# One kernel, a macaron block (feed-forward, attention, feed-forward): attention's steps placed by a table, and rope's crossed halves copied by ScalarE and multiplied on GpSimd

## The diff under test

- Attention's steps get their places from a table, PLACES, with an entry for each step. Two groups' maxima lie one unit later (MAX_LATER).
- Rope: VectorE keeps the cosine product. ScalarE copies the two crossed halves out of PSUM, GpSimd multiplies them by the sine in one operation and adds. The sine's signs move to the other half.
- Start of the first feed-forward: the transposes run tile by tile, each after its own normalised tile, into four banks; the first matmuls wait for each chunk of the LO part; GpSimd waits until all four tiles are normalised.
- End of the first feed-forward: the rows of the query, key and value weights are copied after tiles 5, 6, 8 and 9 (before: 7 to 10), all through the same two staging buffers. The last tile's sign, truncation and cast move into the opening, between the transposes of the next input. The memset of the output bank moves from "cut_aw" to "ak".
- The first weight tiles of the second feed-forward get other places.

```diff
@@ -140,11 +140,10 @@
...
-        (self.w_gu,), (self.w_qkv, self.stacks, self.parts), (_, self.raw_late) = space(
+        (self.w_gu,), (self.w_qkv, self.stacks, self.parts) = space(
...
-            [("qkv", w_qkv, F32R), ("stacks", [KROWS + 3, SLOTS, GH, 2, T], BF16), ("parts", [P, 2, 3, T], BF16)],
-            [("below", w_qkv, F32R), ("raw_qkv", [P, 2, 3 * C], F32)])
+            [("qkv", w_qkv, F32R), ("stacks", [KROWS + 3, SLOTS, GH, 2, T], BF16), ("parts", [P, 2, 3, T], BF16)])
...
@@ -191,14 +190,14 @@
...
-        if k < 2:
-            return self.staging[:, 3 * C * k:3 * C * (k + 1)]
-        return self.raw_late[:, k - 2, :]
+        return self.staging[:, 3 * C * (k % 2):3 * C * (k % 2 + 1)]
...
+CUT_QKV = 5, 6, 8, 9
+QKV_FREE = 4, 5, 6, 6
...
@@ -264,6 +263,11 @@
         early = self.second and isinstance(b, int) and b == 0 and j < EARLY_UPS
         return (5 if early else UP) + j % 2
+    def x_bank(self, b, k):
+
+        first = not self.second and isinstance(b, int) and b == 0
+        return DOWN + k if first else TR + k % 2
+
     def load_x(self, sp, b):
@@ -309,13 +313,26 @@
             last = pe.transpose(sh.ps[:, TR + k % 2, t * P:(t + 1) * P], sh.xa[:, t, k * P:(k + 1) * P], sh.ident[:, :])
         last.then_inc(sh.s_tr, 1)
+    def transpose_first(self, pe):
+
+        sh = self.sh
+        for t in range(NT):
+            pe.wait_ge(sh.s_norm, t + 1)
+            for k in range(NK):
+                last = pe.transpose(sh.ps[:, self.x_bank(0, k), t * P:(t + 1) * P], sh.xa[:, t, k * P:(k + 1) * P], sh.ident[:, :])
+                if t == NT - 1:
+                    last.then_inc(sh.s_tr, 1)
+
     def half_tile(self, pe, b, j, which, bank, free, done, cut):
         xT = self.sh.xT
         wait(pe, free, b * NJ + j - 1)
         pe.wait_ge(cut, j + 1)
         out = self.sh.ps[0:rows(j), bank, :]
+        start = not self.second and isinstance(b, int) and b == 0 and j == 0 and which == 0
         for k in range(NK):
+            if start:
+                pe.wait_ge(self.s_lo, k + 1)
             hi, lo = (self.columns(part, which, j, k) for part in range(2))
             pe.matmul(out, hi, xT[:, HI, k, :], start=(k == 0), stop=False)
             pe.matmul(out, hi, xT[:, LO, k, :], start=False, stop=False)
@@ -410,7 +427,7 @@
...
-        dve.tensor_tensor(sh.xT[:, LO, k, :], sh.ps[:, TR + k % 2, :], sh.xT[:, HI, k, :].bitcast(F32),
+        dve.tensor_tensor(sh.xT[:, LO, k, :], sh.ps[:, self.x_bank(b, k), :], sh.xT[:, HI, k, :].bitcast(F32),
...
@@ -493,10 +511,11 @@
...
-    def inner_dve(self, dve, b, start, ahead):
+    def inner_dve(self, dve, b, start, ahead, last=True):
...
-            self.truncate_inner(dve, b, j)
+            if last or j < NJ - 1:
+                self.truncate_inner(dve, b, j)
...
@@ -524,20 +543,65 @@
...
-QK_PLACES = (
-    ((((-5, 1), (-5, 2), (-5, 4), (-5, 5)), (-5, 6)), (((-5, 7), (-5, 8), (-5, 9), (-5, 10)), (-4, 0))),
...
+PLACES = (
+    ("load", 9, {(): (-9, 5)}),
...
+    ("xt", 7, {(0,): (-6, 0), (1,): (-6, 3), (2,): (-6, 9), (3,): (-6, 10)}),
...
+    ("qk", 6, {(0, 0, 0): (-6, 10), (0, 0, 1): (-5, 2), (0, 0, 2): (-5, 4), (0, 0, 3): (-5, 4), (0, 1, 0): (-5, 7),
...
+    ("turn", 7, {(0, 0, 0): (-5, 3), (0, 0, 1): (-5, 7), (0, 0, 2): (-5, 7), (0, 1, 0): (-5, 9), (0, 1, 1): (-5, 9),
...
+    ("sum", 8, {(0, 0): (-5, 6), (0, 1): (-4, 7), (1, 0): (-3, 3), (1, 1): (-2, 5), (2, 0): (-1, 3), (2, 1): (-1, 10),
...
+    ("hi", 8, {(0,): (-4, 9), (1,): (-2, 9), (2,): (0, 9), (3,): (2, 9)}),
...
+    ("stack", 0, {(0,): (-3, 3), (1,): (-2, 1), (2,): (-1, 2), (3,): (1, 0), (4,): (1, 7), (5,): (1, 9), (6,): (3, 3),
...
+    ("neg", 8, {(0,): (-2, 10), (1,): (0, 0), (2,): (0, 10), (3,): (2, 2), (4,): (3, 1), (5,): (4, 0), (6,): (5, 0),
...
+    ("toprow", 9, {(0,): (-1, 5), (1,): (1, 4), (2,): (1, 4), (3,): (2, 9), (4,): (3, 4), (5,): (4, 7), (6,): (5, 8),
...
-V_PLACES = (
...
-PROJ_PLACES = (
...
+MAX_LATER = (0, 0, 0, 0, 0, 1, 0, 1)
...
@@ -547,62 +611,11 @@
...
-    def put(slot, unit, rank, *step):
...
-    def spread(places, *step):
...
-            put(*places[k // 2 * 2 + 1], 6, *step, k)
...
-            put(*turn, 7, "turn", c, which)
-            put(*turn, 8, "sum", c, which)
...
+    plan = [(slot * NU + unit, rank, (kind, *args)) for kind, rank, places in PLACES for args, (slot, unit) in places.items()]
...
-        put(g - 3, 0 if g % 2 else 2, 0, "stack", g)
...
-            put(g - 2, u + 2, 3, "max", g, u)
...
+            plan.append(((g - 2) * NU + u + 2 + MAX_LATER[g], 3, ("max", g, u)))
+            plan.append((g * NU + u, 2, ("prob", g, u)))
...
@@ -626,7 +640,7 @@
...
-    return [("turn", c, which), ("sum", c, which)]
+    return [*[("turn", c, which, i) for i in range(3)], ("sum", c, which)]
...
@@ -641,7 +655,7 @@
     return [
-        ("constants",), ("cut_aw",), *[("fx", k) for k in range(NK)], *pieces("qk", 0, 0), *turn(0, 0), *pieces("qk", 0, 1), *turn(0, 1),
+        ("constants",), ("lastsign",), ("fx", 0), ("lasttrunc",), ("fx", 1), ("lastcast",), ("fx", 2), ("fx", 3), ("cut_aw",), *pieces("qk", 0, 0), *turn(0, 0), *pieces("qk", 0, 1), *turn(0, 1),
         ("fdown", 0), ("hi", 0), ("rest", 0), ("mid", 0), ("low", 0), ("stack", 0), ("fout", 0), ("fstore", 0), ("fres", 2),
         ("fdown", 1), ("fout", 1), ("fstore", 1), ("fres", 3), ("stack", 1), *pieces("qk", 1, 0), *pieces("qk", 1, 1),
         *turn(1, 0), *turn(1, 1), ("fdown", 2), ("fout", 2), ("fstore", 2), ("ones",), ("fdown", 3), ("masks",), ("fout", 3),
@@ -684,7 +698,7 @@
...
-    for j, (loaded, cut) in enumerate((((3, 0), (3, 5)), ((3, 2), (3, 7)), ((3, 9), (4, 6)), ((3, 10), (4, 9)), ((4, 10), (5, 6)), ((5, 0), (5, 9)))):
+    for j, (loaded, cut) in enumerate((((3, 0), (3, 5)), ((3, 1), (3, 10)), ((3, 9), (4, 4)), ((4, 1), (4, 10)), ((4, 9), (5, 4)), ((5, 2), (5, 9)))):
...
@@ -716,7 +730,7 @@
...
-    own = {step for part in ends for step in part if step[1][0] != "f" and step[1] not in ("ones", "constants", "masks", "cut_aw", "ak", "av")}
+    own = {step for part in ends for step in part if step[1][0] != "f" and step[1] not in SET_UP}
...
@@ -844,8 +858,8 @@
             sp.dma_start(sh.raw_qkv(k), wqkvT[k * P:(k + 1) * P, :]).then_inc(sh.s_w[k], 16)
         for t in range(2):
             f1.load_res(sp, NB - 1, t)
-        sp.wait_ge(f1.s_up, (NB - 1) * NJ + 8)
         for k in range(2, NK):
+            sp.wait_ge(sh.s_w_lo, k - 1)
             sp.dma_start(sh.raw_qkv(k), wqkvT[k * P:(k + 1) * P, :]).then_inc(sh.s_w[k], 16)
         for b, kind, *a in steps:
@@ -854,7 +868,7 @@
             if kind == "fres":
                 f1.load_res(sp, NB - 1, a[0])
             if kind == "constants":
-                sp.wait_ge(sh.s_w_lo, 1)
+                sp.wait_ge(sh.s_w_lo, 3)
                 sp.dma_start(raw_aw[:, :, :], wte.rearrange("(k p) a -> p k a", p=P)).then_inc(s_raw_aw, 16)
                 sp.dma_start(ak_mask[:, :], consts["ak_mask"]).then_inc(s_const, 16)
                 sp.dma_start(av_mask[:, :], consts["av_mask"]).then_inc(s_const, 16)
@@ -947,9 +961,7 @@
             wait(pe, long_free(*step), long_uses[bank_of(*step)][step])
         pe.wait_ge(s_ident, 16)
-        for k in range(NK):
-            f1.transpose_x(pe, 0, k)
-        pe.wait_ge(f1.s_lo, NK)
+        f1.transpose_first(pe)
         f1.inner_pe(pe, 0)
         f1.outer_pe(pe, 0, True, True)
         with pe.Fori(1, NB - 1) as b:
@@ -1156,10 +1168,9 @@
             f1.cut_down_hi(act, j)
         def cut_qkv(j):
-            k = j - 7
-            if k == 0:
-                act.wait_ge(f1.s_up, (NB - 1) * NJ + 6)
-            if k >= 0:
+            if j in CUT_QKV:
+                k = CUT_QKV.index(j)
+                act.wait_ge(f1.s_up, (NB - 1) * NJ + QKV_FREE[k])
                 act.wait_ge(sh.s_w[k], 16)
                 act.activation(w[:, HI, k, :], sh.raw_qkv(k), ACT.Copy).then_inc(sh.s_w_hi, 1)
@@ -1174,10 +1185,14 @@
...
-        f1.inner_act(act, NB - 1, cut_qkv)
+        f1.inner_act(act, NB - 1, cut_qkv, False)
...
+            if kind == "lastsign":
+                f1.sign_inner(act, NB - 1, NJ - 1)
+            if kind == "lastcast":
+                f1.cast_inner(act, NB - 1, NJ - 1)
...
@@ -1222,6 +1237,16 @@
                 k, = a
                 act.wait_ge(s_raw_wp[k % 2], 16 * (k // 2 + 1))
                 act.activation(wp[:, HI, k, :], res[:, k % 2, :], ACT.Copy).then_inc(s_wp_hi, 1)
+            if kind == "turn" and a[2] > 0:
+                c, which, half = a
+                n = 2 * (b * NK + c) + which
+                bank = long_bank(b, "qk", c, which)
+                if half == 1:
+                    act.wait_ge(s_turn, n + 1)
+                    wait(act, s_sum, n - 1)
+                    act.activation(crossed[0:64, which, :], bank[64:128, :], ACT.Copy)
+                else:
+                    act.activation(crossed[64:128, which, :], bank[0:64, :], ACT.Copy).then_inc(long_free(b, "qk", c, which), 1)
```

(102 more changed lines are left out.)

## The computation

```
def ffn(x):                                   # INTER = 1376, ternary weights, f32
    xf = x / 128
    inter = silu(xf @ w_gate.T) * (xf @ w_up.T)
    inter_q = trunc(clip(inter * 128, -128, 127))
    return trunc(clip(inter_q @ w_down.T * 128, -128, 127))

def attn(x):
    q, k, v = split(x @ w_attn.T, 3)          # 32 heads of 16
    q, k = rope(q), rope(k)                   # x * cos + [-x2, x1] * sin
    y = softmax(causal(q @ k.T / 4)) @ v
    ak, av = split(adapter_wte @ w_attn.T, 3)[1:]
    y = y + gating * softmax(q @ ak.T / sqrt(512)) @ av
    return y @ w_proj.T

x = x + 0.5 * ffn(layernorm(x))
x = x + attn(layernorm(x))
x = x + 0.5 * ffn(layernorm(x))
```

## Baseline

| | before |
|---|---|
| median of 3 runs | 1333.42 us (1330.14 to 1344.77) |
| the profiled execution, its own time | 1334.73 us |
| its span in the profile | 1333.0 us |
| granted TensorE clock, mean | 0.982 |
| TensorE busy | 1230.6 us (92%) |
| TensorE weight loads busy | 890.8 us (67%) |
| VectorE busy | 820.3 us (62%) |
| ScalarE busy | 563.6 us (42%) |
| GpSimd busy | 319.7 us (24%) |

### Profiler output for the unedited kernel

How to read it: one execution, slowest core, us unless ns; L and a number is a source line. 1 busy time by engine, 2 the same in 40 slices (tenths; PEclk the granted TensorE clock), 3 DMA queues, 4 the chain that set the end, 5 groups by cost and what they waited for, 6 DMA issues and landing times.

```text
span 1333.0 us, 20366 instructions
## 1 busy us (share of the span) xinstructions
PE 1230.6 (92%) x7292; PEld 890.8 (67%) x7292; DVE 820.3 (62%) x1480; ACT 563.6 (42%) x967; POOL 319.7 (24%) x458
## 2 busy tenths in 40 slices
PE   4999999999888898899898998896989999999998
PEld 3878888887765555555555565554557788888886
DVE  4775556557666776686667675684644556555544
ACT  3533333334214554555455454554663523333232
POOL 3710000004102443433332333434613400000000
PEclk9999999999889999999999999998999999999999
DMA  5412020031135332533234333534404220110101
GB/s 180 145 43 79 1 95 0 24 119 54 28 78 88 49 67 47 96 49 79 54 41 83 60 73 49 96 49 106 134 1 134 90 95 1 40 55 0 64 0 48
DMA packets 55195, 86.44 MB, mean 65 GB/s; under 512 B 6659, under 2 KB 27779, under 8 KB 55107
## 3 DMA queue, kind: packets, MB, share of 16 engines
q1 hardware_dynamic: 54819, 84.76, 26.8%
q10 hardware_dynamic: 288, 0.52, 0.1%
HBM read 47.12 MB, written 12.58 MB: 45 GB/s over the span
## 4 chain that ended last, share of the span: by engine, by line
PE 67%; DVE 12%; SPq 7%; DMA 6%; issue 4%; ACT 3%; POOL 1%; ACTq 0%; DVEq 0%; POOLq 0%
PE all_ps L345 12%; PE all_ps L320 11%; PE all_ps L321 11%; PE all_ps L322 11%; SPq L902 7%; PE all_ps L932 4%; PE all_ps L934 3%; PE all_ps L933 3%; DVE outer_top L1476 3%; PE all_ps L1093 3%; PE all_ps L1068 3%; DMA all_xa<-h 2%; PE all_ps L1108 2%; DMA weights_stacks<-small_top_row 2%; PE all_ps L309 1%
## 5 line engine op out<-in xcount | busy, mean ns | idle before, releaser
L1476 DVE TENSOR_REDUCE outer_top<-all_ps 128x1 f32<-128x384 f32 (+3 forms) x352 | 218.4, 637 | 128.2 <-PE all_ps L1070 126.3
L320 PE MATMUL all_ps<-all_xT,weights_gate_up 128*128 128x512 f32 (+1 forms) x704 | 276.2, 392 | 1.4 <-DVE all_xT L413 1.4
L321 PE MATMUL all_ps<-all_xT,weights_gate_up 128*128 128x512 f32 (+1 forms) x704 | 274.9, 391 | 0.0
L322 PE MATMUL all_ps<-all_xT,weights_gate_up 128*128 128x512 f32 (+1 forms) x704 | 274.9, 390 | 0.0
L1269 ACT ACTIVATE inner_probs<-all_ps 128x512 f32<-128x512 f32 (+1 forms) x352 | 189.5, 557 | 195.5 <-PE all_ps L1093 194.1
L345 PE MATMUL all_ps<-outer_down,inner_inter 128*128 128x512 f32 (+1 forms) x704 | 169.3, 397 | 2.4 <-ACT inner_inter L381 2.4
L1068 PE MATMUL all_ps<-weights_stacks 96*128 96x384 bf16 (+3 forms) x512 | 140.2, 307 | 22.1 <-DVE outer_top L1476 21.7
L1093 PE MATMUL all_ps<-weights_stacks 99*128 99x256 bf16 (+3 forms) x512 | 130.6, 307 | 25.3 <-ACT inner_probs L1269 14.1
L433 DVE SCALAR_TENSOR_TENSOR small_prod<-small_sign,small_prod 128x512 f32<-128x512 bf16 (+1 forms) x120 | 92.5, 771 | 99.3 <-ACT small_sign L376 67.3
L320 PEld LDWEIGHTS all_ps<-all_xT,weights_gate_up 128*128 128x128 f32 (+1 forms) x704 | 130.9, 186 | 31.8 <-DVE all_xT L413 1.8
L345 PEld LDWEIGHTS all_ps<-outer_down,inner_inter 128*128 128x128 f32 (+1 forms) x704 | 131.6, 190 | 29.9 <-ACT inner_inter L381 2.9
(11 more groups left out here) (135 smaller groups left out, 1704.2 us busy)
## 6 DMA issues: line engine op xcount, KB each, us to landing
weights_stacks<-weights_parts SPq DMA_DIRECT2D x384, 64.0 KB
staging_raw<-in_w_gate_up SPq DMA_DIRECT2D x17, 512.0 KB, 3.8
h<-all_res SPq DMA_DIRECT2D x32, 256.0 KB, 2.1
all_xa<-h SPq DMA_DIRECT2D x8, 1024.0 KB, 6.5
all_res<-h SPq DMA_DIRECT2D x32, 256.0 KB, 3.0
staging_raw<-in_w_downT SPq DMA_DIRECT2D x20, 256.0 KB, 3.0
all_res<-in_x SPq DMA_DIRECT2D x16, 256.0 KB, 3.6
out_y<-all_res SPq DMA_DIRECT2D x16, 256.0 KB, 2.0
```

What stands on the lines that cost most here:

```text
L320: pe.matmul(out, hi, xT[:, HI, k, :], start=(k == 0), stop=False)
L321: pe.matmul(out, hi, xT[:, LO, k, :], start=False, stop=False)
L322: mm = pe.matmul(out, lo, xT[:, HI, k, :], start=False, stop=(k == NK - 1))
L1476: dve.tensor_reduce(top[:, g % 2, t, h0:h0 + nh], ps[:, bank, 0:nh * m].rearrange("p (h k) -> p h k", h=nh), AX, ALU.max).then_inc(s_max, 1)
```

## On the chip

The edit saved 3.3% of the run time.

The kernel after takes 1290.4 us (median of 4, 1285.65 to 1295.58), the kernel before 1335.93 us beside it (median of 4, 1330.14 to 1344.77). The ratio is 0.9665, 95% interval 0.9622 to 0.9709: 3.4% faster, about 45 us. The forecast was 1317 us, in a range of 1301 to 1334.

What follows compares the result with a forecast made beforehand. The prediction took TensorE to bound the kernel, busy for 1230.6 of 1333.0 us. From 1333.4 us it took 6 for the start, 8 for attention and 3 for opening and closing, giving about 1317 us, range 1301 to 1334.

Steps and rivals of the forecast that it cites:

- The start, 6 us: First feed-forward's start: GpSimd waits, transposes go tile by tile; first gate matmul at 14.5 to 15 us, not 20.83, about 6 us less.
- A lighter VectorE and later maxima should give back most of that 11.6, 8 us: Attention, 480 to 900 us: of TensorE's 11.6 us wait for the VectorE reduction freeing the maxima's bank, 8 us comes back.
- have room: Attention's rope: ScalarE can take 38 us of copies and GpSimd about 42 us more, relieving VectorE of 44 us.
- Only its about 102 us of idle time can be won: Whole kernel: TensorE is busy 1230.6 of 1333.0 us and no matmul changes, so gains come only from its idle time.
- Another 3 us from the opening and the closing, with no row behind it: Opening and closing: a guessed further gain of 3 us, with no profile row to support it.
- The way to the other side: Attention: GpSimd's two products slow VectorE, stacks come late, 0.5 us in each of 32 groups, 16 lost: 1343 us; slower 0.11.

## Looking back

### Why the prediction was wrong

The main cause of the 45 us is the table of places by itself: with the whole old table put back and all else new the kernel took 1322.8 us, against 1290.4 us with the new one, so the places carry some 32 us (28 by the ratios). By the traces the start and the last batch carry most of the rest; neither was run alone. The rope split carries no gain that can be told from noise: alone, at the old places, it gave 1334.6 us beside 1336.6 us (ratio 0.9984, 0.9951 to 1.0017), and with it undone in the new kernel the time stayed at 1294.3 us (ratio 0.9651, with 0.9665 for the full change).

- **The start, 6 us: right, and for the reasons given.** 5.65 us by the traces. Three VectorE steps over 4 elements took 1.16 to 1.19 us beside GpSimd's subtractions, which ran back to back from 8.74 to 12.44 us; they ended at 10.02, 11.24 and 12.45 us, each with the end of one GpSimd operation, and take 0.16 us now that GpSimd waits. The Trainium skill, "SBUF — State Buffer", section "SBUF: two separate sides", calls the port pair that the two engines share an exclusive lock held for a whole instruction, taken by a VectorE operation with two SBUF inputs as well when GpSimd's operation reads SBUF, while the loser is fully blocked. The trace agrees, as all three steps have two SBUF inputs and waited out one operation each.
- **"A lighter VectorE and later maxima should give back most of that 11.6, 8 us": this step failed, twice over.** The 11.6 us was TensorE's wait, in most of attention, for the VectorE reduction that frees the maxima's bank. First it failed in its cause. VectorE did get 22.5 us lighter in two batches with the rope split alone, but the kernel was not measurably faster: ScalarE got the copies ahead of its exponentials, and TensorE's waits for ScalarE's exponentials rose from 12.2 to 17.8 us (each with one lone stall of some 10 us, so 1.8 to 7.6 without it) while those for VectorE's reductions fell from 17.9 to 11.5. The forecast said that ScalarE and GpSimd "have room" from their busy shares; on engines that work a list in order, what counts is what stands ahead of the instruction that TensorE needs.
- **Second in its size.** The table was read as a carrier for the rope split, and only the one wait at the maxima was priced. It moves nearly every kind of step, and waits of several kinds fell over attention: for the maxima's reduction from 17.9 to 1.0 us, for the crossed sine from 5.6 to none, for the short bank from 6.5 to 0.4. Waits for the stack transfers (7.5 us) are new. Two batches went from 300.0 to 275.0 us, 12.5 us for each batch, where the forecast had 8 us for the whole of attention's middle. The places of all the other steps stood in its sum at nothing; that is the term that was missed. (The sum as written, 1333.4 - 6 - 8 - 3, gives 1316.4, not 1317.)
- **"Only its about 102 us of idle time can be won": wrong in its bound.** 8.2 us came out of what the profile counts as busy, with the same matmuls. In the two batches that was 9.5 of 25 us: by estimate 3.4 of them because TensorE ran 6.8 us less at its lower clock level, the rest because a matmul's modelled end covers a short wait behind it.
- **"Another 3 us from the opening and the closing, with no row behind it": too small, and at another place.** The opening gave nothing: the lead over the kernel before went from 5.7 to 2.8 us up to the first scores, of which by estimate 2.4 us are a granted clock of 0.90 for 0.94 in the last 59.4 us before them. In the last batch one stall of 10.4 us went. A weight tile of the second feed-forward (512 KB) had been issued behind 12 stack transfers and landed at 928.0 us; ScalarE stood 10.07 us before its copy of that tile, and the exponential that TensorE needed came behind the copy. Now the tile goes ahead of the stacks, and a wait of 1.9 us is left; with the tile's new place but the old table it was 4.4. The stall was there to be read in the trace before. The group it stood in went from 26.5 to 17.3 us.
- **The way to the other side,** GpSimd's two products slowing VectorE and the stacks, did not come about: with the rope split alone the time was level.

How much of the 32 us each part of the table brings has no answer by groups. With pv's places alone put back the kernel took 1298.8 us, with those of the projections and the chain to the stacks 1341.4 us, and with those of the rest (maxima, their row, stacks, short bank) 1347.4 us; the last two each lose more than the full old table does. With the projections' places put back a store whose tile is late stands ahead of a stack in SyncE's list: SyncE issued nothing for 14.6 us, ScalarE stood 10.15 us before a copy that needed the stack landed, and TensorE waited 6.37 us for a row issued behind that stack and then for an exponential behind that copy. The clock took part as well: the granted mean was 0.973 and 0.969 in these two kernels against 0.984 in the full change, by estimate at most 16 and 21 us of their losses. That the three groups of places don't add up is shown; which single swap within them saves how much was not tried.

One rival was tested to the end: that the new places only bring the row of maxima out from behind the stack transfers (12 of them, 0.7 us each to issue). Issuing that row from ScalarE gave 8 us in the old table (1322.8 to 1315.2 us, within the noise) and 9 in the new one (1290.4 to 1281.2 us, clear of it). With the row out of SyncE's queue the old table is still 25 us slower than the new one was with it there, so this is a cost that both have. The Trainium skill, "DMA: Bandwidth & Descriptors", section "Rules for kernel authors", says that spreading transfers over issuing engines buys no bandwidth and saves only the sequencer's issue time. The runs fit the second half of that, since such a row waits for up to 9.5 us of issues ahead of it on SyncE; on bandwidth no run here decides.

### What to carry to other kernels

Where several engines work one list of steps in order, price a new order by what stands ahead of each instruction that the bounding engine waits for, batch by batch, and not by busy shares; taking work off one engine is worth nothing if its new owner holds a wait that the bounding engine stands behind. Treat a table of places as one object: keep it or leave it, since half of a good one can be worse than all of the old one. And walk the issue queue of transfers like an engine: one store or load whose data are late, or a large load ahead of a small urgent one, holds back all that is behind it.

### What was not expected of the hardware

- A short wait does not show as idle time on TensorE: at the same granted clock of 0.99 the same two batches of matmuls had 273.78 us of busy time with the old places in the new kernel and 267.35 us with the new ones.
- Some waits cost more than their own length. Behind the 10.4 us stall of the kernel before, the granted clock stood at its lower level for 6.2 us of work, with 512-column matmuls of 0.63 us where they take 0.39 us at the upper level. After waits of 1.9, 2.8 and 2.2 us in attention it was lower for 3.4 us each.
- Between the kernels before and after the clock made little difference all the same: the means of 0.982 and 0.984 over the two spans are by estimate some 3.5 us of the 45.
- Moving a single small transfer for each group (32 in all) from SyncE's queue to ScalarE's took 9 us off the whole kernel (1290.4 to 1281.2 us).
